# Order of two stores in SyncE's turn of an attention pass

**Profiler page.** The page is one execution under the profiler, slowest core; times in us unless marked ns, Lnnn a source line. Parts: engine busy times, 40 slices in busy tenths (PEclk is TensorE's granted clock), DMA queues, the critical chain, the costliest instruction groups (busy, mean ns, idle before and its releaser), DMA issues. The chain is left out here.

```text
span 4181.4 us, 115496 instructions
## 1 busy us (share of the span) xinstructions
PE 3543.6 (85%) x29084; PEld 2799.5 (67%) x29084; DVE 3404.2 (81%) x14326; ACT 3199.1 (77%) x10376; POOL 3052.2 (73%) x3979
## 2 busy tenths in 40 slices
PE   5669999999999999999996984888888888888887
PEld 3347777777777777777774763666666666666666
DVE  8868888888888888888886974787777777777787
ACT  7878888888888888888885742677776777677676
POOL 5658888888888888888883002688887888888886
PEclk7779999999999999999998987899999999999999
DMA  7842222222222222222224994111111111111111
GB/s 256 281 156 69 69 68 66 71 68 69 68 66 71 68 69 68 67 69 68 69 68 155 393 418 167 29 44 46 43 43 48 42 44 41 49 41 44 44 41 31
DMA packets 383896, 385.01 MB, mean 92 GB/s; under 512 B 22432, under 2 KB 321440, under 8 KB 379296
## 3 DMA queue, kind: packets, MB, share of 16 engines
q1 hardware_dynamic: 383648, 382.65, 29.0%
HBM read 213.75 MB, written 168.82 MB: 91 GB/s over the span
## 5 line engine op out<-in xcount | busy, mean ns | idle before, releaser
L597 ACT ACTIVATE prob<-score,least 128x256 f32<-128x256 f32 x2048 | 1018.3, 505 | 0.1
L509 DVE CUSTOM_DVE_ANT_0 score<-psS,bias 128x256 f32<-128x256 f32 x2048 | 744.4, 420 | 52.1 <-PE psS L737 48.3
L1399 ACT ACTIVATE scaled<-psE,gate 128x128 f32<-128x128 f32 x2048 | 558.3, 394 | 45.1 <-PE psE L77 26.6
L75 PE MATMUL psE<-ewh,xh_m 128*128 128x512 f32 x1024 | 447.6, 437 | 157.6 <-DVE acc L1324 84.9
L664 PE MATMUL psT<-ident,prob 128*128 128x128 f32 x4096 | 575.4, 273 | 0.5 <-ACT probT L631 0.5
L1425 ACT ACTIVATE xc<-t,bsc,rsc 128x128 f32<-128x128 f32 x512 | 204.1, 481 | 428.0 <-POOL bsc L1180 428.0
L505 DVE COPY probT<-psT 128x512 f32<-128x512 f32 x768 | 518.1, 675 | 1.3 <-PE psT L664 1.2
L664 PEld LDWEIGHTS psT<-ident,prob 128*128 128x128 f32 x4096 | 459.8, 141 | 6.6 <-issue 0.9
L1324 DVE SCALAR_TENSOR_TENSOR acc<-psE,gate,acc 128x128 f32<-128x128 f32 x1536 | 447.7, 343 | 2.3 <-DVE acc L1324 0.7
L76 PE MATMUL psE<-ewl,xh_m 128*128 128x512 f32 x1024 | 404.5, 395 | 0.0
L77 PE MATMUL psE<-ewh,xl_m 128*128 128x512 f32 x1024 | 404.1, 395 | 0.0
(11 more groups left out here) (202 smaller groups left out, 11147.1 us busy)
## 6 DMA issues: line engine op xcount, KB each, us to landing
x<-in_x SPq DMA_DIRECT2D x64, 512.0 KB, 4.5
zt_scratch<-zt SPq DMA_DIRECT2D x64, 512.0 KB, 5.0
zT<-zt_scratch SPq DMA_DIRECT2D x256, 128.0 KB, 2.5
x_t<-in_x SPq DMA_DIRECT2D x256, 128.0 KB, 2.3
t_scratch<-t SPq DMA_DIRECT2D x256, 128.0 KB, 1.8
wx_scratch<-wx SPq DMA_DIRECT2D x64, 512.0 KB, 3.7
t1b<-t_scratch SPq DMA_DIRECT2D x64, 512.0 KB, 10.0
wxb<-wx_scratch SPq DMA_DIRECT2D x32, 1024.0 KB, 14.2
```

Source lines behind the costliest of these rows:

```text
L75: pe.matmul(out, x_h, w_h, start=True, stop=False)
L509: last = dve.tensor_tensor_reduce(out=score[a][:, t, n, :], in0=psS[n][:, t * COLS:(t + 1) * COLS], in1=bias[:, t, n, :], scale=1.0, scala ...
L597: last = act.activation(prob[v][:, t, n, :], score[v][:, t, n, :], ACT.Exp, bias=least[v][:, t, n:n + 1], scale=-1.0, accum_out=total[v][: ...
L1399: last = act.activation(scaled[t // WID][:, t % WID, e, :], psE[i][:, 1, e * P:(e + 1) * P], ACT.Identity, scale=gate[b][:, t, 4 + e:5 + e])
```

**Old kernel.**

- time, median of 3: 4184.95 us (4184.78 to 4186.35)
- the profiled execution: time, span: 4183.21 us, 4181.4 us
- busy, share of the span: TensorE 85%, VectorE 81%, ScalarE 77%, GpSimd 73%
- mean granted TensorE clock: 0.958

**Task.**

```python
# x (1, 256, 256, 128); row attention with 4 heads of 32, pair bias
x = x + attention(layernorm(x))           # softmax(q k / sqrt(32) + bias), gated, @ Wo
t = tokens(x)                             # t1: the residual, 65536 x 128
Wx = layernorm(t) @ W.T                   # wx: the input of the recurrence, normed over all tokens
...                                       # yt = sigmoid(Wx_t + yt @ V.T) over 65536 steps, t2 = t + y
...                                       # layer 1: grid mixer, then top-2 of 8 experts
```

**Change tried.** In SyncE's turn the block that stores the projected state wx (every fourth turn) is moved ahead of the block that stores the residual tile t1. The waits and transfers themselves are the same.

```diff
                 if inside(k + 1):
                     need(sp, t1_s, k - 2)
                     sp.dma_start(x_t[(u + 1) % 4][:], x_v[k + 1]).then_inc(x_in[(u + 1) % 4], 16)
-                if inside(k - 1):
-                    need(sp, t1_s, k)
-                    sp.dma_start(t1_v[k - 1], t1[(u - 1) % 2][:]).then_inc(t1_out[(u - 1) % 2], 16)
                 if inside(k - 3) and (u - 3) % RG == RG - 1:
                     need(sp, wx_s, k - 2)
                     settle(sp, passed_sp)
                     sp.dma_start(wx_rows(k - 3), wx[:].rearrange("p (k s) l -> p k (s l)", s=BLK)).then_inc(wx_out, 16)
+                if inside(k - 1):
+                    need(sp, t1_s, k)
+                    sp.dma_start(t1_v[k - 1], t1[(u - 1) % 2][:]).then_inc(t1_out[(u - 1) % 2], 16)
```

**Predicted.** TensorE was taken to set the attention pass's pace, busy 28.52 of 30.70 us. From 4185 us, 134 us of gaps and 5 us of lowered clock came off, giving 4046 us, range 4025 to 4080.

**After the run.** The edit saved 3.8% of the run time.

| | before | after |
|---|---|---|
| time, median of 4 | 4185.65 us (4184.78 to 4188.39) | 4025.33 us (4023.19 to 4026.87) |
| ratio to before | | 0.9616, 95% interval 0.9599 to 0.9632 |
| span of the profiled execution | 4181.4 us | 4023.5 us |
| first to last wx copy (the attention pass but for its ends) | 301.1 to 2271.9: 1970.8 us | 301.1 to 2113.0: 1811.9 us |

The kernel became 160 us faster, 3.8%. All of it lies between the first and the last wx copy, which came 158.9 us closer together; from the last copy to the end of the span it is 1909.5 us before and 1910.5 us after.

A forecast was written before the change was run, and what follows sets the result against it.

The forecast's parts named there:

- the store would leave about 4.9 us earlier: SyncE's wx store in the attention pass: waiting for the copy's end alone, it goes out near 1216.0, about 4.9 us earlier.
- some 2.7 us of slack: At ScalarE's next copy into wx: the earlier store exceeds the 2.22 us lateness, closing the gap with some 2.7 us left.
- The later store of the residual tile: On SyncE: this store moves back by at most one 0.58 us issue; its buffer is written again only two turns later.
- VectorE and ScalarE did not become the limit: In the attention pass: some gain may be given back where DVE (27.21 of 30.70 us busy) and ScalarE become tight.
- time outside the pass: Outside the attention pass: everything stays as it was.
- The way to a slower end of 4340 us: Early large store delays the row's input loads, say 2.5 us net per four rows, giving 4340 us; slower had chance 0.01.
- The gap: TensorE's wait for the wx copy in the attention pass: 133.6 us in 62 gaps, all taken off TensorE's path.
- The lowered clock: TensorE's granted clock fell from 1.00 to 0.95 in a gap's stretch: 5 to 12 us more if gaps cause it, otherwise nothing.

**Why the prediction was right in its mechanism and short in its size.**

**The main cause.** SyncE works through its list in order. In the old list the 512 KB store of the projected state stood behind a wait for the residual tile, which VectorE delivered 4.35 us after the state itself was ready (1220.26 and 1215.91 us in one turn of the trace). The store landed 2.2 us too late for ScalarE's next copy into the single wx buffer, and TensorE, which has no slack in this pass, stopped for 2.12 us in every fourth row. With the store ahead of that wait four rows take 28.24 us in place of 30.50 us. Times 63 this is 142 us; another 17 us come from twelve stretches of half clock that no longer occur. First to last copy shrank by 158.9 us, the kernel by 160 us, from 4185.65 to 4025.33 us.

**Shown, not only argued.** With the new order but the wait for the residual tile kept in front of the store, the kernel took 4130.16 us, and TensorE still paused for 1.55 us in every fourth row. With the old order and the wait taken away (the residual tile of the row before is stored, which is long ready), it took 4025.25 us. So the wait between the data and its store is the cost: with the order already changed it alone makes 105 us. The order of the two transfers is worth nothing once the wait is gone; here it was the means by which the store got ahead of it. The step of 55 us between the 4130 us and the 4185 us of before fits the 0.63 us per four rows (30.50 - 29.87, 40 us in all) that the issue of the residual tile's store took on SyncE ahead of the other, and eleven drops of the clock that the shorter gap no longer brought (15 us).

The Trainium skill, "DMA: Bandwidth & Descriptors", section "Anatomy of one DMA — SWDGE (gpsimd) path", says of DMA engines in general, beside its account of GpSimd's transfers, that they do not wait on semaphores; the wait happens on the issuing sequencer before dispatch. The traces of SyncE's stores agree: the store went out 0.25 us after its copy where nothing stood between, and 5.04 us after it (1215.91 to 1220.95) where the wait did.

**What the prediction had right.** It said that the store would leave about 4.9 us earlier, close the gap and leave some 2.7 us of slack: it left about 4.8 us earlier relative to the copy's end, and landing 3.5 us after 1226.51 it was done some 2.9 us ahead of the copy at 1232.90. The later store of the residual tile showed no cost (TensorE is busy in all of the period), VectorE and ScalarE did not become the limit (26.93 and 26.67 us busy of 28.25), and time outside the pass stayed. The way to a slower end of 4340 us, the early large store holding up the input loads by more than the gap, did not open: the loads landed 2.3 to 2.4 us after their issue, and 2.3 to 2.5 us before (medians from 700 to 1900 us).

**What failed: two terms of the sum were sized too small.** 4046 us was forecast, 21 us above the result; the range of 4025 to 4080 us had its lower end just where the time fell (4025.33 us as the median, 4024 us as 0.9616 of the 4184.95 us of before).

- The gap was taken as TensorE's idle time, 133.6 us in 62 waits. The period is the better measure: the time between two stores shrank by 2.26 us, 63 times, 142.4 us. The row of waits names 2.15 us of each and lacks one of the 63; between two stores TensorE was idle 2.18 us (30.50 - 28.32), and its work took 0.08 us more (28.32 for 28.24). The missing gain here is 9 us.
- The lowered clock was given 5 us, "5 to 12 us more if gaps cause it". It was worth 16.7 us, 12 times 1.39 us. The stretch with the gap at 1223 us had been read, and its length of 31.90 us beside 30.70 us put one drop at 1.2 us; what was not done was to count the drops over the whole pass. That gaps cause them was left open in the prediction. Eight added copies by ScalarE, which rebuilt the idle stretch without a late store, took 4173.14 us and brought back twelve drops, so the idle stretch is their cause.

Together they make 9 + 12 = 21 us. With its own terms at their largest, 134 and 12 us, the prediction comes to 4039 us; no term stood behind the 14 us from there down to 4025 us, so that the time fell on the end of the range is luck. The trace before already held better sizes for both terms: 63 x 2.18 us idle and 12 x 1.39 us of lowered clock are 154 us, or 4031 us.

**What to carry to other kernels.**

In a queue that issues in program order, what a transfer waits for is also every wait ahead of it: sort the issues of a turn by the time at which their data is ready, and read from the timeline how long after its data each one goes out. Where an engine with no slack pauses once in n turns, size the gain by the period (time between two like events with the gap, less the busy time of that engine in it), and count how often the granted clock falls behind such a pause, since closing the pause gives that back too. To learn whether a reordering or a wait did the work, run the two mixed cases.

**What the runs showed of the hardware that was not expected.**

Idle stretches of about 2 us were enough to bring TensorE's clock down, but not each of them did. With one of 2.12 us in every 30.5 us TensorE came back at half clock in 12 of 63 cases; with one of 1.55 us in every 29.87 us this happened once; with none, never in the steady part of the pass, 1778 us at the full level. The length of the pauses and their spacing changed together between these runs, so that the length alone made the difference is not shown. The drops came mostly 154 or 184 us apart, behind every fifth or sixth pause, both when a late store and when eight small copies made the pause. Each cost 1.4 us. Why one pause brings the drop and the four or five of equal length before it don't was not tried.
